# Storing unchanged tiles two tiles ahead of their use, in a GroupNorm and per-patch top-k kernel

## The diff under test

In turn t of its loop SyncE stores tile t + 2 instead of tile t, and tiles 0 and 1 are stored before the loop. Each store still waits for the load of its own tile, which for tiles from 4 on was issued in the turn before. The places of copies, of stores of finished dense tiles and of loads in the loop stay as they are, and so does the code of all other engines.

```diff
+            def store_early(tile):
+                if tile < ALL_TILES and not (dense(tile) or copied_tile(tile)):
+                    store_tile(tile)
+
             for quarter, signal in enumerate(first_loaded):
                 part = slice(quarter * PIX // 4, (quarter + 1) * PIX // 4)
                 sp.dma_start(ring[0][:, part], x[0, :, part]).then_inc(signal, 16)
             for tile in range(1, RING):
                 load_tile(tile)
+            for tile in range(RING - 2):
+                store_early(tile)
             for tile in range(ALL_TILES):
-                if not (dense(tile) or copied_tile(tile)):
-                    store_tile(tile)
+                store_early(tile + RING - 2)
                 if tile < TILES:
                     for _ in range(COPIES[tile]):
                         copy_half()
```

## The computation

```python
def _L0_conv_ref(x):
    s = W_GRAD * _grad_mag(x) + W_ACT * jnp.abs(x)
    sp = s.reshape(n, C, nh, P, nw, P).mean(axis=(3, 5))
    sp = sp.reshape(n, C, num_patches)
    order = jnp.argsort(-sp, axis=1)
    ranks = jnp.argsort(order, axis=1)
    mask = (ranks < k).astype(x.dtype)
    mask_sp = mask.reshape(n, C, nh, nw)[:, :, :, None, :, None]
    out = (x.reshape(n, C, nh, P, nw, P) * mask_sp).reshape(n, C, H, W)
    return out
...
x = x + _L0_conv_ref(_gn(x))
```

## Where the time went without the edit

| | |
|---|---|
| time, median of 2 runs | 2293.39 us (2290.57 to 2296.22) |
| time of the profiled execution | 2291.38 us |
| its span | 2289.6 us |
| VectorE busy | 1742.8 us (76%) |
| TensorE busy | 1632.4 us (71%) |
| ScalarE busy | 1596.8 us (70%) |
| GpSimd busy | 1466.1 us (64%) |
| moved by DMA | 746.70 MB, mean 326 GB/s |

### Profiler output for the unedited kernel

How to read it: one execution, slowest core, us unless ns; L and a number is a source line. 1 busy time by engine, 2 the same in 40 slices (tenths; PEclk the granted TensorE clock), 3 DMA queues, 4 the chain that set the end, 5 groups by cost and what they waited for, 6 DMA issues and landing times.

```text
span 2289.6 us, 18293 instructions
## 1 busy us (share of the span) xinstructions
PE 1632.4 (71%) x4304; PEld 803.5 (35%) x4304; DVE 1742.8 (76%) x3382; ACT 1596.8 (70%) x2561; POOL 1466.1 (64%) x1632
## 2 busy tenths in 40 slices
PE   6899886786366858878836865888887875878500
PEld 3444443343133323434313332444443432434200
DVE  8999997997268659999827765999997975989600
ACT  5677656994555766799644675689969676579944
POOL 5756556566257656767626755777776875767756
PEclk9999988889789879998968988999899997989855
DMA  9999996899788668589979766958996886956785
GB/s 401 395 401 404 410 425 280 321 394 429 303 328 340 263 256 341 230 315 375 428 332 379 302 252 268 374 225 315 368 401 257 324 328 252 365 206 257 289 321 192
DMA packets 95868, 746.70 MB, mean 326 GB/s; under 512 B 25256, under 2 KB 25256, under 8 KB 76176
## 3 DMA queue, kind: packets, MB, share of 16 engines
q1 hardware_dynamic: 22032, 536.88, 57.6%
q0 software_dynamic: 73728, 208.66, 23.6%
HBM read 427.82 MB, written 402.65 MB: 363 GB/s over the span
## 4 chain that ended last, share of the span: by engine, by line
DVE 42%; issue 25%; ACT 12%; POOL 9%; DVEq 4%; DMA 4%; PE 2%; another core or an unknown queue 1%; POOLq 0%; SPq 0%
DVE larger L665 18%; DVE stats L645 12%; ACT thrown L611 5%; DVEq L633 4%; POOL slots L345 4%; ACT slots L566 3%; POOL out_dram L360 3%; DMA ring<-in_x_dram 3%; ACT vertical L605 3%; DMA slots<-in_x_dram,rows 2%; ACT place L595 1%; PE vertical L508 1%; DVE sums L682 1%; DVE record L648 1%; DVE sums L672 1%
## 5 line engine op out<-in xcount | busy, mean ns | idle before, releaser
L508 PE MATMUL vertical<-ring,plus 128*128 128x512 f32 (+2 forms) x1536 | 829.3, 624 | 284.1 <-ACT vertical L605 283.8
L509 PE MATMUL vertical<-ring,minus 128*128 128x512 f32 (+2 forms) x1536 | 791.2, 598 | 0.0
L665 DVE SCALAR_TENSOR_TENSOR larger<-ring 128x960 bf16<-128x960 f32 x448 | 730.3, 1671 | 16.0 <-issue 1.3
L566 ACT ACTIVATE slots<-slots,offset,factor 128x1024 f32<-128x1024 f32 x256 | 311.3, 1228 | 473.2 <-issue 429.7
L645 DVE BATCH_NORM_STATS2 stats<-ring 128x6 f32<-128x512 f32 x1024 | 629.7, 675 | 9.9 <-DMA ring<-in_x_dram 9.7
L315 POOL TENSOR_TENSOR place<-ring 128x960 f32<-128x960 f32 x192 | 460.8, 2400 | 240.3 <-ACT place L595 240.2
L611 ACT ACTIVATE thrown<-ring,record 128x1024 bf16<-128x1024 f32 x512 | 581.5, 1136 | 3.4 <-DVE record L656 1.8
L508 PEld LDWEIGHTS vertical<-ring,plus 128*128 128x128 f32 x1536 | 293.1, 205 | 546.0 <-ACT vertical L605 305.1
L605 ACT ACTIVATE vertical<-vertical 128x960 f32<-128x960 f32 x384 | 364.9, 950 | 165.4 <-PE vertical L509 165.4
L509 PEld LDWEIGHTS vertical<-ring,minus 128*128 128x128 f32 x1536 | 311.3, 203 | 362.5 <-issue 362.5
L360 POOL DMA_INDIRECT out_dram<-slots,rows x256 | 292.1, 1141 | 90.2 <-issue 74.3
(11 more groups left out here) (95 smaller groups left out, 1239.5 us busy)
## 6 DMA issues: line engine op xcount, KB each, us to landing
ring<-in_x_dram SPq DMA_DIRECT2D x63, 4096.0 KB, 16.3
out_dram<-ring SPq DMA_DIRECT2D x42, 4096.0 KB
out_dram<-ring SPq DMA_DIRECT2D x32, 2048.0 KB
out_dram<-in_x_dram SPq DMA_DIRECT2D x12, 2048.0 KB, 56.8
ring<-in_x_dram SPq DMA_DIRECT2D x4, 1024.0 KB, 7.9
slots<-in_x_dram,rows POOLq DMA_INDIRECT x256
out_dram<-slots,rows POOLq DMA_INDIRECT x256
```

Source lines behind the costliest of these rows:

```text
L508: nc.tensor.matmul(to, plus[:], a, start=True, stop=False)
L509: done = nc.tensor.matmul(to, minus[:], b, start=False, stop=True)
L566: done = nc.scalar.activation(slot(n, j), slot(n, j), ACT.Identity, scale=factor[:, q:q + 1], bias=offset[:, q:q + 1])
L665: nc.vector.scalar_tensor_tensor(out=larger[w % 3][:].rearrange("p (r c) -> p r c", r=PATCH), in0=xs[:, w, :, 2:], scalar=0.0, in1=xs[:, w ...
```

## A guess before measuring

The prediction took DMA engines to bound the first image and ScalarE's waits for late gathered slots the middle of later images. It summed 2293 + 12 - 32 = 2273 us, range 2225 to 2315 us.

## Timing with the edit

New time over old: 0.984, so faster.

The changed kernel takes 2256.32 us (2254.79 to 2257.85) where the kernel before took 2293.39 us: a ratio of 0.984, 95% interval 0.981 to 0.988. The prediction was 2273 us with 2225 to 2315 us.

What follows compares the result with a forecast made beforehand.

Steps and rivals of the forecast that it cites:

- 12 us of loss in the first image: First image: loads come later behind two more stores and some eight holes, most of it given back; counted as +12 us.
- 32 us of gain in the second and third: Images two and three: first two stores move into the previous image's dense tiles, last two tiles lose theirs; 16 us, twice.
- the nothing put for the fourth image: Fourth image: the moved stores only change places, so no gain or loss was counted.
- the steady part: Steady tiles: still one load and one store each; a hole of about 2 us that gathers can use; counted as nothing.
- The predicted gain of the last tiles of an image: Images two and three: two intervals of 33.8 and 27.3 us fall to 22.7 us without stores, 11.1 + 4.6 = 16 us.
- counted as free: First two stores of images two and three: moved into dense tiles where only 256 to 340 GB/s flow, no cost counted.
- what comes back: First image: most of the loss returns, as tiles 10 and 11 have no store left where gathers start; +12 us remains.
- The loss was put at 37 us: First image: holes and later loads cost 37 us if nothing is given back.
- 21 us from two more stores ahead of each load: First image: each load has two more stores ahead of it, 8.4 MB, 21 us.
- 16 us from holes: First image: some eight short holes in SyncE's queue, about 2 us each as an estimate, 16 us.

## Review

### Why the time came out near the prediction, and by another way

The change makes SyncE store each unchanged tile two tiles ahead of its use, which means that SyncE waits for that tile's load to land before it stores. It took 2256.3 us instead of 2293.4 us, 1.6% less; 2273 us had been predicted, from 12 us of loss in the first image and 32 us of gain in the second and third. The total held; of the terms that it was added up from, only the nothing put for the fourth image did.

**The main cause.** The gain comes from the wait, not from the earlier stores. With the wait alone in the later images, and every store in its old turn, the kernel took 2189.4 us beside 2298.8 us. With the wait placed behind the store instead of ahead of it, it took 2299.6 us beside 2296.4 us, so all of the gain hangs on the store being held until a load has landed. ScalarE cannot go on before the slots, the buffers that GpSimd's gathers fill, are there, and a gather hardly advances while loads and stores are queued on the DMA engines: from 650 to 665 us of the kernel before, GpSimd's queue moved 0.42 MB beside 5.80 MB of SyncE's. With the store held, SyncE's queue runs empty for a moment when a load lands, and gathers and scatters get through there: from 719 to 723 us of the kernel with the wait alone, GpSimd's queue moved 0.74 MB beside 0.03 MB. ScalarE's idle time before gathered slots fell from 473.2 to 361.7 us by it, 111.5 us, about the whole gain; with the wait behind the store it was 458.6 us. In the second image, behind a first pause of 11 us in both, ScalarE stood four times for 28.0 to 47.2 us, 132 us in all; with the wait alone it stood five times for 13.0 to 26.3 us, 94 us in all. In the stall looked at closely ScalarE started 33.1 us after the gather's issue instead of 44.2 us, with three transfers of 4.2 MB issued until then instead of four; in the next it was 33.2 us with four, and in three others 42.4 to 50.0 us, so how the gain divides among the stalls is not shown.

**The step that failed: the steady part was put at nothing.** The prediction saw that a store which follows the landing of a load leaves a short hole in SyncE's queue, and that gathers can use it, but counted nothing, as no byte is added or removed. GpSimd's transfers did use the holes, 0.74 MB in the 4 us of one, and holding the store that makes the hole is the largest effect in the kernel, 109 us when nothing else is changed: a gather does not wait for all the bytes of a period, it waits for those that the DMA engines move ahead of it.

**The predicted gain of the last tiles of an image was not there.** Losing their stores was to bring two intervals down to 22.7 us, the time of a tile without a store, 16 us an image. Tiles 26 and 27 took 33.0 and 29.8 us before and 33.0 and 29.8 us after. The time of 22.7 us was taken from the spacing of six loads in the first tiles of the last image, two of which went out together at 1678 us; tiles 49 to 52 themselves took 119.3 us before, 29.8 us each. And no channels are ranked there; in tile 26 they are, and VectorE alone fills the tile. The stretch of tile 26 in windows, before and after (busy us of TensorE's matmuls and weight loads, VectorE, ScalarE and GpSimd, then clock, DMA share and GB/s):

```profile
874.00:907.00 33.00, 25.85 (x70) 13.03 (x69) 31.58 (x62) 23.33 (x40) 23.37 (x26) 0.90 0.84 338
```

```profile
869.00:902.00 33.00, 26.88 (x74) 13.56 (x73) 31.57 (x64) 23.94 (x40) 23.37 (x25) 0.90 0.63 235
```

VectorE is busy for 31.6 of 33 us in both, while the DMA share falls from 0.84 to 0.63: the store was gone, and nothing had waited for it.

**The moved stores cost, where they were counted as free.** They were to go into dense tiles where only 256 to 340 GB/s flow, but the slices with these figures lie in the middle of the second image. In tiles 15 and 31, the last dense tiles of the first two images, the kernel before moved 375 and 368 GB/s, with a DMA share of 0.94 and 0.92 (the same columns, each of the two tiles):

```profile
453.00:486.00 33.00, 28.24 (x73) 13.64 (x72) 31.50 (x67) 31.02 (x47) 23.24 (x25) 0.90 0.94 375
1035.00:1068.00 33.00, 28.29 (x78) 13.62 (x76) 30.13 (x69) 32.23 (x49) 26.31 (x29) 0.95 0.92 368
```

With the moved stores tile 15 got longer, from 33.3 to 41.9 us, and tile 31 from 32.3 to 41.9 us; so did tile 52, from 27.3 to 38.9 us, which had no store beside it before. In the later images the wait with moved stores took 2227.8 us and the wait alone 2189.4 us, so moving them cost 38 us. With only the first two stores of the second and third image early, the kernel took 2278.5 us beside 2298.8 us; as these stores wait for their loads too, it is not shown that moving them had any part in that gain. In the fourth image the moved stores were to change places only, and that came out: from tile 47 to tile 63 it gained 2.4 us.

**The first image: right in size, wrong in what comes back.** The loss was put at 37 us, 21 us from two more stores ahead of each load and 16 us from holes, and tile 11 was indeed 39.4 us later. With the waits alone it was 18 us later, so the two parts are about as they were put. But most of it was to come back when gathers start, down to 12 us; only 10.5 us did, in tile 12, and 27.8 us were still there at tile 13. With early stores in the first image alone the kernel took 2317.4 us beside 2298.8 us, a loss of 19 us. With early stores in the later images alone it took 2227.8 us, 28 us less than with the whole change.

So the result is a gain of 109 us from holding back the stores of the later images, of which moving them gives back 38 us and the first image another 28 us: 2227.8 us with the first image as it was, 2256.3 us with the whole change. That the total fell near the prediction is a cancelling of errors, which is luck.

The Trainium skill, "DMA: Bandwidth & Descriptors", section "Queues, rings and completion order", says that each DMA engine takes turns between the queues that have work, a whole packet at a time. The trace agrees: from 650 to 665 us of the kernel before, with transfers of both in progress, each queue moved 193 packets, SyncE's 5.80 MB and GpSimd's 0.42 MB, so that gathers and scatters got 7% of the bytes. Over the whole run SyncE's queue moved 536.88 MB in 22032 packets, 24.4 KB each, and GpSimd's 208.66 MB in 73728 packets, 2.8 KB each. In the whole stalled stretch from 620 to 672 us 20.5 MB were moved, of which four transfers of 4.2 MB are 16.8 MB; the other 3.7 MB, 18%, went to gathers and scatters, and the first and last microseconds of it were free of SyncE's transfers.

### What to carry to other kernels

When one engine's transfers are waited for and another's are not, look at what stands queued at the moment that the urgent one is issued, not at the bytes of a period: issuing an unhurried store a little later can be worth more than issuing it early. Do it only where the DMA engines have time left: in the first image, where they are saturated, the waits for landings cost a tenth of the rate, 362 GB/s instead of 404. And take the price of a tile "without the wait" from a tile that does the same computation.

### What the runs showed of the hardware

A wait for each landing before the next transfer, with one store, one copy and one load in flight, lowered the DMA rate of a saturated stretch (80 to 280 us) from 404 to 362 GB/s, a tenth; as an estimate from the first load an idle of 2 us in 26 us, 8%, had been expected, and the DMA share fell by just that, from 1.00 to 0.92. Unexpected was how little a gather advances beside queued loads and stores: in 15 us GpSimd's queue moved 193 packets with 0.42 MB and SyncE's 193 packets with 5.80 MB. In the 4 us around a landing, with hardly anything of SyncE's queued (0.03 MB), GpSimd's moved 0.74 MB.
